# Where GpSimd issues the slot table's scatters in the self-attention of a perceiver block

### What does this kernel compute?

```python
x = x + cross_attention(layernorm(x), ctx)        # 16 heads, 257 context rows of width 256
x = x + self_attention(layernorm(x))              # rotary q and k, k and v from a 256-wide latent
x = x + moe(layernorm(x))                         # 8 experts, top 2, hidden 768, silu(h) * g

# in the last stage
gate_logits = xf @ Wr
w, idx = top_k(gate_logits, 2); w = softmax(w)
out = sum over the two experts of w * ((silu(xf @ W1[e]) * (xf @ W3[e])) @ W2[e])
```

### What does the change do?

In turns 6 to 13 one tile is sent per turn, in turns 14 and 15 two tiles each. The sends now stand behind the first power of the turn and ahead of the rotation of the queries, and wait until the scores of the turn are done. The first gather of tokens moves from turn 14 to turn 15, ahead of the sends there. Tiles 12 and 13 are sent behind the last power, after the loop. The carrier instruction ahead of the gather reads a constant table and not `count`.

```diff
@@ self_attention_and_routing
     ends = {at + n - 1: g for g, (at, n) in enumerate(groups)}
+    sends = {i + 6: [i] for i in range(8)} | {n_tile - 2: [8, 9], n_tile - 1: [10, 11]}
+    assert n_tile == 16 and groups[2] == (8, 4)
@@ its GpSimd stream
                 for i in range(n_tile):
                     if i:
                         power(vN2, gN2, i - 1, mvb, rstdb)
+                    if i in sends:
+                        pS.wait(pool, i, "done")
+                        if i == n_tile - 1:
+                            first_tile.gather(pool, n_early * P)
+                        for j in sends[i]:
+                            send(j)
                     if has(i + LEAD):
                         rotate(i + LEAD, aQ, qraw, qr, "q")
                     if has(i + LEAD + 2):
                         power(vN, gN, i + LEAD + 2, mv, rstd)
                     if has(i + LEAD):
                         rotate(i + LEAD, aK, kraw, kr, "k")
-                    for g, (at, n) in enumerate(groups):
-                        for j in range(n):
-                            if i == min(at + n + 2 + j, n_tile - 1) and at + n + 1 < n_tile:
-                                send(at + j)
-                    if i == n_tile - 2:
-                        first_tile.gather(pool, n_early * P)
                 power(vN2, gN2, n_tile - 1, mvb, rstdb)
+                for j in range(n_tile - 4, late_group):
+                    send(j)
                 pool.wait_ge(sent_early, 32 * n_early)
@@ FirstTile.gather
-            pool.tensor_tensor(self.carrier[:, c:c + 1], self.count[:, 0:1], self.count[:, 0:1], ALU.add)
+            pool.tensor_tensor(self.carrier[:, c:c + 1], self.tiles.level[:, 0:1], self.tiles.level[:, 0:1], ALU.add)
```

### Where does the old version spend its time?

One profiled execution on the slowest core, in us unless ns is written; L12 is line 12 of the kernel. 1 busy time (PEld: TensorE's weight loads), 2 busy tenths in 40 slices (PEclk: granted clock), 3 DMA queues, 4 the chain that ended last, 5 costly groups with the idle time before them and its releaser, 6 DMA issues. The chain is left out here.

```text
span 1614.1 us, 40131 instructions
## 1 busy us (share of the span) xinstructions
PE 1489.9 (92%) x15380; PEld 1301.1 (81%) x15380; DVE 1075.7 (67%) x1885; ACT 801.7 (50%) x1497; POOL 546.4 (34%) x793
## 2 busy tenths in 40 slices
PE   5899999999999999997899888668999999999997
PEld 4788888888888888775787777568999999999996
DVE  1566666656665666664778676668888788887884
ACT  3566666666666666663332222134555555555452
POOL 1122222122122222222866665542333333333332
PEclk9999999999999999997999999769999999999999
DMA  8100100000001011000010014127778888788871
GB/s 296 34 27 22 28 27 20 26 26 20 26 26 26 20 26 26 23 12 0 15 42 29 29 35 145 48 75 233 262 247 274 279 270 269 234 275 274 265 254 43
DMA packets 127069, 173.84 MB, mean 108 GB/s; under 512 B 13097, under 2 KB 85737, under 8 KB 126962
## 3 DMA queue, kind: packets, MB, share of 16 engines
q1 hardware_dynamic: 116578, 145.29, 27.8%
q0 software_dynamic: 10384, 27.05, 4.6%
HBM read 157.05 MB, written 18.93 MB: 109 GB/s over the span
## 5 line engine op out<-in xcount | busy, mean ns | idle before, releaser
L1926 DVE TENSOR_TENSOR lo<-raw,hi 128x1024 fp32r<-128x1024 f32 x207 | 246.1, 1220 | 7.5 <-ACT hi L1862 6.1
L52 PE MATMUL mo_bank<-xT_hi,hi 128*128 128x256 f32 x768 | 217.5, 283 | 3.4 <-DVE xT_lo L1935 2.8
L54 PE MATMUL mo_bank<-xT_lo,hi 128*128 128x256 f32 x768 | 216.3, 282 | 0.0
L53 PE MATMUL mo_bank<-xT_hi,lo 128*128 128x256 f32 x768 | 216.1, 281 | 0.0
L1862 ACT CAST hi<-raw 128x1024 fp32r<-128x1024 f32 x207 | 208.2, 1049 | 2.0 <-PEq L830 2.0
L535 ACT ACTIVATE Pr<-xa_s,nmax 128x257 f32<-128x257 f32 x256 | 119.2, 473 | 123.2 <-DVE nmax L610 123.2
L1882 ACT ACTIVATE sl<-mo_bank 128x256 f32<-128x256 f32 x117 | 45.1, 386 | 252.3 <-PE mo_bank L54 249.4
L577 DVE TENSOR_TENSOR PT_lo<-xa_s,PT_hi 128x512 fp32r<-128x512 f32 x128 | 82.3, 685 | 113.8 <-ACT PT_hi L504 113.8
L52 PEld LDWEIGHTS mo_bank<-xT_hi,hi 128*128 128x128 f32 x768 | 146.0, 190 | 10.0 <-issue 5.4
L52 PE MATMUL xa_s<-zT_hi,QK_hi 128*128 128x258 f32 x512 | 150.7, 294 | 2.4 <-DVE zT_lo L564 1.3
L53 PEld LDWEIGHTS mo_bank<-xT_hi,lo 128*128 128x128 f32 x768 | 145.9, 190 | 3.4
(11 more groups left out here) (284 smaller groups left out, 3985.9 us busy)
## 6 DMA issues: line engine op xcount, KB each, us to landing
raw<-in_L_ffn_W_dram SPq DMA_DIRECT2D x207, 512.0 KB
raw<-in_ctx_dram SPq DMA_DIRECT2D x64, 256.0 KB, 2.6
out_dram<-x_res SPq DMA_DIRECT2D x16, 256.0 KB
xs<-xn SPq DMA_DIRECT2D x16, 256.0 KB
x_res<-in_x_dram SPq DMA_DIRECT2D x1, 3840.0 KB, 19.2
raw_o<-in_L_xattn_Wo_dram SPq DMA_DIRECT2D x1, 1024.0 KB, 5.7
raw_q<-in_L_xattn_Wq_dram SPq DMA_DIRECT2D x1, 1024.0 KB, 8.8
VL<-v_last_rows SPq DMA_DIRECT2D x64, 2.0 KB
```

The costliest lines, as they stand in the source:

```text
L52: pe.matmul(out, lh, rh, start=start, stop=False)
L53: pe.matmul(out, ll, rh, start=False, stop=False)
L54: return pe.matmul(out, lh, rl, start=False, stop=stop)
L1926: vW.done(dve.tensor_tensor(lo, raw, hi.bitcast(F32), ALU.subtract), f"p{c}{q}")
```

### How fast was the old version?

| what | value |
|---|---|
| device time, median of 3 | 1612.22 us (1611.18 to 1612.64) |
| the profiled execution | 1616.04 us, its span 1614.1 us |
| TensorE busy | 1489.9 us, 92% |
| VectorE busy | 1075.7 us, 67% |
| ScalarE busy | 801.7 us, 50% |
| GpSimd busy | 546.4 us, 34% |
| mean granted TensorE clock | 0.968 |
| self-attention stage, by the timeline | about 748 to 1070 us |

### What happened to the run time?

Run time stayed within half a per cent, down by 0.32%.

The changed kernel takes 1610.79 us (median of 36 executions, 1603.39 to 1617.38) against 1615.47 us for the kernel before in as many. The ratio is 0.9968 with a 95% interval of 0.9957 to 0.9980, that is 5.2 us less, between 3.2 and 6.9 (the two medians alone lie 4.7 us apart, inside that interval). The forecast of 1598 us from 1612.22 was a ratio of 0.991.

The account below looks back on a forecast made before the run. TensorE was taken to bound a plain turn, 14.86 us busy of 15.00. Some 17.5 us removed, 3 us added and zero at the end made 14.5 us off 1612.22: 1598 us, 1593 to 1606 in 8 of 10 cases.

Parts of the forecast that it names:

- What bounds the stage: Self-attention loop over token tiles: TensorE bounds a plain turn, 14.86 us busy of 15.00.
- scatters at the end of a turn starve the next scores: Score matmuls beside the 2.7 us scatter pair: 128 go five at a time, with 0.47 us idle between.
- What the new place costs: Beside query product and latents: 0.3 to 0.5 us a turn added for descriptors and later rotation, 3 us in all.
- GpSimd's gap: GpSimd's 2.42 us wait for qraw in a plain turn; the 2.7 us pair there delays the rotation about 0.3 us.
- What the moved turns save: Turns freed of scatters beside their scores: some 17.5 us removed over eight turns.
- four turns with routing work: Turns whose routing work makes VectorE late anyway: 0.5 to 1 us removed in each.
- The end of the stage: Last tile: power freed of two scatters, gather and two pairs still beside last weighted product; zero, give or take 1 us.
- The way in which it might have ended slower: Pair starves latents and keys, holds rotation; eight turns each lose a microsecond net, about 1620 us; slower by over 0.2%: 0.05.

### Why was the prediction wrong?

**What bounds the stage, and that scatters at the end of a turn starve the next scores: right.** The forecast read the 128 small score matmuls going five at a time as the cost of the scatter pair beside them. With the pair moved behind the scores they run in 1.29 us without a gap, and turn 8 of the loop went from 19.40 us to the 15.14 of a turn without scatters. With the pairs of turns 6 to 13 put back to the end of the turn, and nothing else undone, the kernel took 1616.41 us against 1615.8 for the kernel before, and the scores stood still again, 1.8 us a turn. (The forecast took a plain turn for 15.00 us; cut at the scores it takes 15.14, so its savings were 0.1 us a turn too high.)

**What the new place costs: wrong, and this decided the outcome.** The forecast put 0.3 to 0.5 us a turn on it, 3 us in all, for latents that meet descriptors and a later rotation. The rotation did start only 0.25 us later in plain turns (5.23 us after the scores instead of 4.98). But the forecast looked at GpSimd's gap and at TensorE, and left out that VectorE's probability multiply starts in that same gap. The multiply reads two operands from SBUF (`Ex` and `ri`), and where GpSimd's rotation was released while the last scatter still ran and before the multiply began, it took 3.92, 3.87 and 3.68 us instead of 0.69, in three turns of the trace. Each of these turns grew by 3.0 to 3.1 us against the kernel before, 9.2 us together, since the transpose of the probabilities, `latT_lo` and then the keys on TensorE stand behind it: TensorE waited 3.23, 3.29 and 3.09 us for `latT_lo` there. This is the main cause of the small gain: with one wait added, so that the rotation starts only when the multiply is done, the kernel took 1603.64 us, 8.1 less than the changed kernel beside it (ratios 0.9912 and 0.9973 to the kernel before, intervals apart). That is from four executions only, but the trace shows the same: no multiply of these turns takes over 0.69 us, and the first of the three turns is back at 15.15 us. The total is then close to what was forecast for the change (0.991). That agreement is in part luck, as the savings turn by turn were not those forecast (below).

**Which turns are hit.** Of 32 such multiplies in four traces (two of the changed kernel, two of it with extra GpSimd multiplies in turns 1 to 4), 11 took 3.7 to 3.9 us and 21 took 0.69. In all 11 the copy of `qraw`, for which the rotation waits, had ended 0.14 to 0.25 us before the multiply started; in all 21 it ended less than 0.07 us before it, or after. With the wait added (and two scatter pairs moved to other turns) the copy of `qraw` was 0.21 and 0.26 us early in two turns, and the multiply took 0.69 us all the same. So whoever is ready first while the last scatter runs goes first. In a turn whose softmax is late on VectorE, that can be the rotation; in the 21 turns with the short multiply the rotation was never ahead by more than 0.06 us. So it differs from execution to execution which turns pay: turn 13 took 15.68 us in one trace and 20.47 in another.

The Trainium skill, SBUF — State Buffer (section "SBUF: two separate sides"), says that VectorE and GpSimd share one port pair as an exclusive lock, that a VectorE instruction with two SBUF inputs needs it against a GpSimd instruction that reads SBUF, and that whoever starts first has it for the whole instruction. The traces with extra GpSimd multiplies ahead of the rotation agree with that rule: with such a plain multiply in progress the probability multiply took 1.32 us, ending 0.55 us after it, ahead of a rotation that in one turn had been ready for 1.06 us. Behind the scatters the measurement goes further than the rule: in the first of the three turns the multiply waited for the scatter and then for three rotation instructions, 3.4 us, without a turn in between. Why the order is kept there is not shown; that a running scatter alone does not hold the multiply up is, since the 0.69 us ones ran beside it too. The measurement decides, and a forecast by one instruction's length would have been too low.

**What the moved turns save: less than forecast, and wrong turn by turn.** The forecast took 2.8, 4.4, 4.5 and 3.3 us off four turns, those whose starved scores are in turns 7, 8, 11 and 12 of the loop. Turns 8 and 11 gave 4.3 and 3.5. Turn 7 gave 0.7, and turn 12 lost 0.7. It took 0.5 to 1 us off each of four turns with routing work (9, 10, 13 and 14): turn 13 gave 3.8 and turn 14 0.9, while turns 9 and 10, where their multiply was short, took 19.3 to 20.0 us, no less than the 19.39 and 19.00 before. Turns 7, 8 and 11 to 14 together gave 12.5 us; 17.5 was forecast for all eight.

In turns 7 and 12 TensorE stands in the weighted sum, the turn's other block of 128 small matmuls: 1.90 and 1.58 us, with a clock of 0.84 over turn 12. With no scatter in those two turns 1.34 and 0.75 us of it remained. The traces point at a cause that no run tested. The stall comes ahead of the same matmul in every trace that has it, the 107th in turn 7 and the 115th in turn 12, where the kernel before has it too (0.76 us). In turn 7 a 16 KB transfer of the DMA queue that the profile calls `instruction` began 1.5 us before the stall in all six traces that have it, and landed 1.3 to 1.5 us before the stall's end. Long transfers come with long stalls: 1.40 us with a stall of 1.34, without a scatter in the turn; 1.95 to 2.14 with 1.90, and 2.85 with 2.71, where there is one. So TensorE may be waiting for its next instructions there; this is argued and not shown. What it costs the median execution stays open, as the clock differs between traces: turn 7 took 17.19, 20.37 and 21.18 us in three of them, at granted clocks of 1.00, 0.83 and 0.84.

**The end of the stage: zero as forecast, within the measurement.** With only the new order of turns 14, 15 and behind the loop, the ratio to the kernel before was 0.9994 (0.9975 to 1.0013).

**The way in which it might have ended slower: half seen.** It was told as the pair starving latents and keys and holding the rotation. The keys were indeed late in the three turns, by 3.1 to 3.3 us, but because of VectorE's `latT_lo` and not for lack of instructions. The total did not end slower.

### What carries over to other kernels?

Before work is moved into an engine's gap, look at what the other engines do in that gap, and above all at whether VectorE runs an instruction with two SBUF operands while GpSimd will now be busy: the gap may be what kept the two apart. If two engines race for something, order them by a wait on the one that the path needs; here half a microsecond of waiting on GpSimd bought 8. And when an engine's busy time grows without new work, list its longest instructions before anything else.

### What did the runs show of the hardware?

- A VectorE multiply of 128x512 with both operands in SBUF takes 0.69 us alone, 1.32 when a GpSimd multiply has 0.77 us left, and 3.68 to 3.94 when it starts beside a GpSimd scatter while GpSimd's next instruction is already released. Beside a scatter without that, it takes 0.69.
- A GpSimd instruction pays in the same way when it is second: mostly 1.5 to 1.8 us instead of 1.29 for the rotation's first product (`part_cos`).
- While a scatter (`DMA_INDIRECT`) runs on GpSimd, TensorE gets about five small matmuls per 0.74 us; wide matmuls beside a pair of them show no gap (877.8 to 880.3 us of the changed kernel, turn 6). TensorE can also stand in a block of small matmuls in a turn with no scatter at all (1.34 and 0.75 us), at a fixed place in its stream and soon after a 16 KB transfer of the `instruction` queue has begun.
